# Second attention by products of its weights with keys and values, made in other stages

### What does this kernel compute?

```python
q = (text_hidden @ Wq).reshape(B, T_text, N_HEADS, HEAD_DIM).transpose(0, 2, 1, 3)
k = (vision_tokens @ Wk).reshape(B, T_vis, N_KV_HEADS, HEAD_DIM).transpose(0, 2, 1, 3)
v = (vision_tokens @ Wv).reshape(B, T_vis, N_KV_HEADS, HEAD_DIM).transpose(0, 2, 1, 3)
k = jnp.repeat(k, GROUPS, axis=1)
v = jnp.repeat(v, GROUPS, axis=1)
scores = jnp.einsum('bhtd,bhsd->bhts', q, k) / scale
scores = jnp.where(mask, scores, -jnp.inf)
attn = jax.nn.softmax(scores, axis=-1)
out = jnp.einsum('bhts,bhsd->bhtd', attn, v)
out = out.transpose(0, 2, 1, 3).reshape(B, T_text, N_HEADS * HEAD_DIM)
return out @ Wo
```

### What does the change do?

The scores are computed as x times A, with A = Wq times the keys of a head, and the layer's sum as probabilities times B, with B = the values times Wo of a head. A and B depend only on the context and the weights. With them the kernel makes 40 products ("folds", each one bank of 512 columns in f32): 4 for the keys, 16 for A, 4 for the values, 16 for B. Eight stand in the first attention's prologue, 16 in its units, 4 in the norm behind it, 5 in the experts' mix, 4 in the next norm, 3 in the second attention. ScalarE and DVE copy them out of PSUM.

The second attention now has 8 turns of 4 heads of one batch, 11 steps. A turn's scores are a mask product in bf16 and two f32 products of 512 columns; the maxima and exponentials read PSUM. Its mix is four f32 products of 256 columns straight into the layer's sum. Queries, high and low parts, the score copy and the projection are gone. The loads are in another order (ctx second; the experts' weights wait for the first attention's twelfth fold), 6 chunks of the gated weights instead of 5 are rounded in the second attention, the angles are computed with fewer instructions, three of the units' low parts go from DVE to GpSimd, and buffers share memory.

```diff
+HEADS = 4
+QUARTERS = H1 // HEADS
+SCORED = NB * QUARTERS
+N_KEYS, N_A, N_VALUES, N_B = KV1 // 2, KV1 * DK, KV1 // 2, KV1 * NB
+A_AT, VALUES_AT, B_AT = N_KEYS, N_KEYS + N_A, N_KEYS + N_A + N_VALUES
+IN_PROLOGUE, IN_ROPE, IN_NORM1, IN_MOE, IN_NORM2 = (range(a, b) for a, b in ((0, 8), (8, 24), (24, 28), (28, 33), (33, 37)))
+IN_SCORES = range(37, N_FOLDS)
...
-            rope.multiply(pe)
-            vis.keys(pe)
-            moe.multiply(pe)
-            vis.values(pe)
-            vis.multiply(pe)
+            rope.multiply(pe, fold)
+            for n in IN_NORM1:
+                fold.multiply(pe, n)
+            moe.multiply(pe, fold)
+            for n in IN_NORM2:
+                fold.multiply(pe, n)
+            vis.multiply(pe, fold)
...
+            t.ps.wait_filled(sp, ("fold", VALUES_AT - 1))
+            w1_at, w2_at = MOE["w1"][0], MOE["w2"][0]
             load(t.moe[:, 0:w1_at], a["moe"][:, 0:w1_at], "moe_front_loaded")
...
+class Fold:
...
+    def multiply(self, pe, n):
...
+        o = ps.claim(pe, ("fold", n))
...
+        elif n < VALUES_AT:
...
+            for r in range(REP):
+                at = (REP * g + r) * D + k * P
+                last = pe.matmul(o[:, r * T:(r + 1) * T], t.wq_t[:, at:at + P], t.kv1[:, g, :], start=True, stop=True)
+        else:
...
+            last = pe.matmul(o[:], t.kv1[:, g, b * P:(b + 1) * P], t.wo[half][:, h:h + REP, :].rearrange("p h d -> p (h d)"),
+                             start=True, stop=True)
+        ps.fill(last, ("fold", n))
...
-        warm(pe, t, WARM)
+        fold.multiply(pe, 0)
+        fold.multiply(pe, 1)
         self.turn(pe, 0)
+        fold.multiply(pe, 2)
         self.turn(pe, 1)
+        fold.multiply(pe, 3)
...
+            if n < N_UNITS:
+                fold.multiply(pe, IN_ROPE[n])
             if n >= self.LAG:
                 self.mix(pe, n - self.LAG)
...
+    FOLDS_ON_ACT = (0, 1, 3, 5, 7, 9, 11, 13, 15)
...
+            if n in self.FOLDS:
+                fold.multiply(pe, IN_MOE[self.FOLDS.index(n)])
             pe.wait_ge(sem("hidden_gated"), n + 1)
...
+    def scores(self, pe, n):
...
+        pe.matmul(o[:], t.ones16[:], t.mask_bias[:, b].rearrange("p h n -> p (h n)"), start=True, stop=False)
+        for k in range(DK):
+            ps.wait_emptied(pe, ("fold", A_AT + (2 * j + 1) * DK + k))
+            last = pe.matmul(o[:], self.xt[b][:, k * P:(k + 1) * P],
+                             t.a[:, k, b, j * HEADS:(j + 1) * HEADS, :].rearrange("p h n -> p (h n)"), start=False, stop=k == DK - 1)
...
+        for h in range(HEADS):
+            last = pe.matmul(o[:, 0:D], self.pt[n % self.NT][:, h * P:(h + 1) * P], t.b[j][:, b, h, :],
+                             start=j == 0 and h == 0, stop=j == QUARTERS - 1 and h == HEADS - 1, skip_group_check=True)
...
+        for s in range(SCORED):
+            self.maxima(dve, s)
+            for i in chunks.at_step(s):
+                chunks.round(dve, i)
+            self.reciprocals(dve, s)
```

More of the change, by code:

```diff
@@ L75 @@
 CHUNK = GATED_COLS // CHUNKS
+RAW_EARLY = 6
 FRONT = dict(wq=(0, DK * D), wkv=(DK * D, 2 * D), wout=(DK * D + 2 * D, DK * D))
@@ L86 @@
 VIS, at_ = {}, 0
-for name_, n_ in (("wk", KV1 * P), ("wv", KV1 * P), ("wq", DK * H1 * P), ("wo", H1 * D)):
+for name_, n_ in (("wk", KV1 * P), ("wv", KV1 * P), ("wq_t", H1 * D), ("wo", H1 * D)):
     VIS[name_] = (at_, n_)
@@ L188, in program @@
         ("warm", 0): [0], ("warm", 2): [2], "ct": [7], "qk": [2, 3], "v": [6], "xt": [4, 5], ("kt", 1): [4], ("qt", 1): [5], "kt": [0], "qt": [1],
-        "top": [2, 3], "score": [4, 5], "mix": [6, 0, 1], "neg": [7], "at": [7], "proj": [0, 1],
-        "xt1": [4], "h": [5], "router": [4], "hid": range(4), "gate_t": [5], "wide": [4, 5], "acc": [4], "sum": range(6, 8)})
-    t.x = [sb(f"x{i}", [P, NB, D], F32) for i in range(5)]
+        "top": [2, 3], "score": [4, 5], "mix": [6, 1], "neg": [7], "at": [7], "proj": [0, 1],
+        "xt1": [4], "h": [5], "router": [4], "hid": range(4), "gate_t": [5], "wide": [4, 5], "acc": [4], "sum": range(6, 8),
+        ("xt2", 0): [5], ("xt2", 1): [4], "s1": range(3), "t1": [3, 4],
+        **{("fold", n): [banks[n % len(banks)]] for banks, stage in (([7, 6], IN_PROLOGUE), ([0, 7], IN_ROPE), ([2, 3], IN_NORM1), ([5], IN_MOE),
+                                                                    ([0, 1, 2, 3], IN_NORM2), ([5], IN_SCORES)) for n in stage}})
+    x = sb("x", [P, NB, D], F32)
+    t.x = [x] * 5
     t.xb = sb("x_plus_bias", [P, NB, D], F32)
+    t.xn = [sb("x_normal", [P, NB, D], F32)] * 4
     t.ctx = sb("ctx", [P, NB, C], F32)
@@ L198, in program @@
     t.pos = sb("pos", [P, NB, 2], F32)
-    t.mask = sb("mask", [P, NB * P], U8)
+    t.mask = sb("mask", [1, NB * P], U8)
+    t.mask_bias = sb("mask_bias", [1, NB, HEADS, P], BF16)
+    t.ones16 = sb("ones16", [1, P], BF16)
+    with ExitStack() as stack:
+        moe_front = MoeFront(sb_of(stack))
     t.front = sb("front", [P, FRONT_COLS], F32)
     with ExitStack() as stack:
-        t.vis_parts = {(name, part): [stack.enter_context(nc.sbuf_tensor(f"{name}_{part}{i}", [P, DK * REP * P], F32R)) for i in range(VIS_PARTS)]
-                       for name in ("wq", "wo") for part in ("high", "low")}
+        t.wk = sb_of(stack)("wk", [P, KV1 * P], F32)
+        t.wq_t = sb_of(stack)("wq_t", [P, H1 * D], F32)
+        rotation = Rotation(sb_of(stack))
     t.moe = sb("moe", [P, MOE_COLS], F32)
-    t.vis = sb("vis", [P, VIS["wq"][0]], F32)
+    t.raw_late = sb("gated_raw_late", [P, (CHUNKS - RAW_EARLY) * CHUNK], F32)
+    sb("moe_room", [P, 34 * 256 - MOE_COLS - (CHUNKS - RAW_EARLY) * CHUNK], F32)
+    t.a = sb("queries_by_keys", [P, DK, NB, H1, P], F32)
     with ExitStack() as stack:
         t.rope_blocks = [stack.enter_context(nc.sbuf_tensor(f"blocks{g}", [P, GUNITS, PER, P], F32R)) for g in range(GROUPS)]
-    t.vis_qo = sb("vis_qo", [P, VIS_COLS - VIS["wq"][0]], F32)
+    with ExitStack() as stack:
+        gated = Gated(t, sb_of(stack))
+    t.b = [sb(f"values_by_out{j}", [P, NB, HEADS, D], F32) for j in range(QUARTERS)]
+    with ExitStack() as stack:
+        rotation.stack = [stack.enter_context(nc.sbuf_tensor(f"stack{b}", [P, 2 * H0, SLOT], F32R)) for b in range(NB)]
+    t.wo = [sb(f"wo{i}", [P, H1 // 2, D], F32) for i in range(2)]
+    with ExitStack() as stack:
+        t.wv = sb_of(stack)("wv", [P, KV1 * P], F32)
+        t.kv1 = sb_of(stack)("vision_keys_values_t", [P, KV1, T], F32)
+    t.gated = sb("gated_weights", [P, GATED_COLS], BF16)
     t.rows = sb("rows", [P, ROW_COLS], F32)
@@ L235, in program @@
     with ExitStack() as stack:
[L236 to L241, removed]
+        rope = RopeAttention(t, sb_of(stack), rotation)
+    t.raw = sb("gated_raw", [P, RAW_EARLY * CHUNK], F32)
     with ExitStack() as stack:
-        moe = Experts(t, sb_of(stack))
+        chunks = GatedWeights(t, sb_of(stack))
+    wide = sb("gates_spread", [P, E, T], F32)
     with ExitStack() as stack:
         vis = VisionAttention(t, sb_of(stack))
-    with ExitStack() as stack:
-        gated = Gated(t, sb_of(stack))
+    moe = Experts(t, sb, moe_front, wide)
+    fold = Fold(t)
     with nc.Block(no_gpsimd_drain=True) as block:
@@ L269, in _ @@
                 load(t.front[:, at:at + n], a["front"][:, at:at + n], name + "_loaded")
+            at, n = VIS["wk"]
+            load(t.wk[:], a["vis"][:, at:at + n], "wk_loaded")
+            at, n = VIS["wq_t"][0], HEADS * D
+            for i in range(QUARTERS):
+                load(t.wq_t[:, i * n:(i + 1) * n], a["vis"][:, at + i * n:at + (i + 1) * n], f"wq_t_loaded{i}")
+            at, n = VIS["wv"]
+            load(t.wv[:], a["vis"][:, at:at + n], "wv_loaded")
             at, n = FRONT["wout"]
@@ L272, in _ @@
             load(t.rows[:], a["rows"].to_broadcast([P, ROW_COLS]), "rows_loaded")
+            load(t.mask[:], a["mask"].rearrange("(o b) k -> o (b k)", o=1), "mask_loaded")
             load(t.bias[:], a["bias"], "bias_loaded")
@@ L294, in _ @@
             t.on_act = act
[L295 to L299, removed]
+            rope.activate(act, fold)
+            for n in IN_NORM1:
+                fold.out(act, n)
+            moe.activate(act, chunks, fold)
+            for n in IN_NORM2:
+                fold.out(act, n)
+            vis.activate(act, chunks, fold)
             gated.activate(act)
@@ L312, in _ @@
         def _(dve):
-            rope.vector(dve)
+            rope.vector(dve, fold)
             moe.vector(dve, chunks)
@@ L342, in constants @@
     pool.memset(t.rope_blocks[1][:].bitcast(F32), 0.0).then_inc(t.sem("blocks_cleared1"), 1)
+    pool.memset(t.ones16[:], 1.0).then_inc(t.sem("mask_bias_ready"), 1)
+    pool.wait_ge(t.sem("mask_loaded"), 16)
+    pool.tensor_scalar(t.mask_bias[:], t.mask[:].rearrange("p (b k) -> p b k", k=P).unsqueeze(2).to_broadcast([1, NB, HEADS, P]),
+                       BIG, -BIG, ALU.mult, ALU.add).then_inc(t.sem("mask_bias_ready"), 1)
 def layer_norm(dve, t, x, xn, s_ready, wait):
```

(191 more changed lines are left out.)

314 lines of the change are left out of this document (85 added, 229 removed).

### Where does the old version spend its time?

One profiled execution on the slowest core, in us unless ns is written; L12 is line 12 of the kernel. 1 busy time (PEld: TensorE's weight loads), 2 busy tenths in 40 slices (PEclk: granted clock), 3 DMA queues, 4 the chain that ended last, 5 costly groups with the idle time before them and its releaser, 6 DMA issues.

```text
span 176.4 us, 2661 instructions; the slowest of 8 cores (171.3 to 176.4 us)
## 1 busy us (share of the span) xinstructions
PE 142.5 (81%) x916; PEld 121.0 (69%) x916; DVE 122.0 (69%) x244; ACT 100.2 (57%) x233; POOL 68.6 (39%) x108
## 2 busy tenths in 40 slices
PE   7199669879899989999989997847999459789622
PEld 7188448657898867788855996736998349589410
DVE  6307797985747325399988365598698788963892
ACT  3033698836696359995127758818746446413901
POOL 2685629985522180000009219554455057001000
PEclk9858999955555899999999999996999988999995
DMA  3879930000006989940000000000000000000001
GB/s 88 248 196 333 351 142 0 0 2 6 0 0 238 349 271 275 345 189 4 0 0 0 2 0 4 2 0 0 0 4 0 0 0 0 4 0 0 0 0 59
DMA packets 2718, 13.72 MB, mean 78 GB/s; under 512 B 777, under 2 KB 1554, under 8 KB 2194
## 3 DMA queue, kind: packets, MB, share of 16 engines
q1 hardware_dynamic: 2706, 13.56, 23.8%
HBM read 13.30 MB, written 0.26 MB: 77 GB/s over the span
## 4 chain that ended last, share of the span: by engine, by line
PE 37%; DVE 33%; ACT 17%; issue 6%; DMA 4%; SPq 1%; POOL 0%; DVEq 0%; ACTq 0%
ACT vision_probs L1315 6%; PE bank L948 5%; PE bank L935 5%; PE bank L373 4%; PE bank L545 4%; DMA ctx<-in_ctx 4%; DVE gated_raw L1444 3%; DVE top L840 3%; DVE vision_top L1352 3%; DVE vision_top L1350 2%; DVE vision_scores L1345 2%; DVE gated_weights L1446 2%; ACT blocks L662 2%; PE bank L1176 2%; DVE w_room L1401 2%
## 5 line engine op out<-in xcount | busy, mean ns | idle before, releaser
L1315 ACT ACTIVATE vision_probs<-vision_scores,vision_top 128x128 f32<-128x128 f32 x32 | 12.4, 390 | 15.8 <-DVE vision_top L1352 15.8
L366 POOL TENSOR_TENSOR ln_rstd<-ln_var,minus_half 128x2 f32<-128x2 f32 x4 | 2.8, 707 | 45.6 <-DVE ln_var L356 45.6
L373 PE MATMUL bank<-ones 128*128 128x128 f32 x100 | 15.7, 318 | 1.2 <-DVE ones L765 1.0
L373 PEld LDWEIGHTS bank<-ones 128*128 128x128 f32 x100 | 14.7, 230 | 2.0 <-DVE ones L765 1.0
L545 PE MATMUL bank<-q_t,blocks 128*128 128x128 f32 x64 | 14.7, 370 | 1.2 <-ACT q_t L647 1.2
L1168 POOL TENSOR_TENSOR wq_low<-vis_qo,wq_high 128x512 fp32r<-128x512 f32 x8 | 10.3, 1298 | 11.5 <-ACT wq_high L1162 11.5
L1333 POOL TENSOR_TENSOR vision_probs<-vision_probs,vision_den 128x512 f32<-128x512 f32 x8 | 8.3, 1039 | 15.1 <-DVE vision_den L1360 15.1
L545 PEld LDWEIGHTS bank<-q_t,blocks 128*128 128x128 f32 x64 | 12.7, 276 | 1.6 <-ACT q_t L647 1.6
L1265 PE MATMUL bank<-attention_t,vision_values 128*128 128x256 f32 x32 | 10.4, 457 | 3.8 <-DVE attention_t L1380 3.8
L840 DVE TENSOR_REDUCE top<-bank 128x4 f32<-128x512 f32 x16 | 10.6, 685 | 3.9 <-PE bank L523 3.9
L759 POOL TENSOR_TENSOR probs_lo<-probs,probs_hi 128x512 f16<-128x512 f32 x8 | 9.3, 1177 | 7.8 <-ACT probs_hi L634 7.8
(11 more groups left out here) (223 smaller groups left out, 417.6 us busy)
## 6 DMA issues: line engine op xcount, KB each, us to landing
vis_qo<-in_vis SPq DMA_DIRECT2D x1, 4096.0 KB, 16.6
gated_raw<-in_gated SPq DMA_DIRECT2D x1, 3072.0 KB, 18.2
moe<-in_moe SPq DMA_DIRECT2D x1, 2688.0 KB, 18.5
vis<-in_vis SPq DMA_DIRECT2D x1, 1024.0 KB, 11.3
front<-in_front SPq DMA_DIRECT2D x3, 256.0 KB, 6.6
moe<-in_moe SPq DMA_DIRECT2D x1, 520.0 KB, 11.7
rows<-in_rows SPq DMA_DIRECT2D x1, 388.0 KB, 7.3
x<-in_x SPq DMA_DIRECT2D x1, 256.0 KB, 2.9
```

The lines of the kernel that those rows point to most:

```text
L373: last = pe.matmul(o[:, 0:P], t.ones[:], t.ones[:], start=True, stop=True)
L1315: act.activation(self.pr[g % self.NP][:, n, :], self.sm[g % self.NS][:, n, :], ACT.Exp, scale=SCALE1, bias=self.top[:, g, n:n + 1], accum_ ...
```

### What were the times without the change?

| | |
|---|---|
| median of 3 runs | 177.21 us (177.06 to 178.47) |
| the profiled execution's own time | 178.21 us |
| its span, slowest core (all: 171.3 to 176.4) | 176.4 us |
| granted clock, by core | 0.853 to 0.897 |
| busy, PE / DVE / ScalarE / GpSimd | 142.5 / 122.0 / 100.2 / 68.6 us |
| HBM read | 13.30 MB |

### Faster or slower?

The kernel now needs 10.2% more time.

The changed kernel takes 195.5 us (median of 4 runs) where the kernel before takes 177.13 us on the same chip: 1.102 times as long (95% interval 1.095 to 1.109). The forecast was 169 us, so both its direction and its range missed.

A forecast was written before the change was run, and what follows sets the result against it. The prediction took PE, at about 4.5 us a turn, to bound the second attention. Sum: 177.2 - 19 + 4 + 1 + 7 - 1 = about 169 us, 8 times in 10 between 161 and 176 us.

The forecast's parts named there:

- 19 us gained in the second attention: Second attention: stage falls from 60.5 us to about 41.5 us, and the mask's 1.3 us goes too; 19 us saved.
- 4 in the experts: Experts' mix, where PE runs without a gap: five folds add 4 us.
- 1 in the prologue: Prologue: six copies on ScalarE's chain, less a moved table load, add 1 us.
- 6 in the first attention: First attention: 16 folds add 14 us PE work, full clock takes back half; 7 us more, 1 less in projection.
- the slowest engine as the pace of a turn: Second attention: PE at about 4.5 us a turn sets the pace, over DVE's 3.8 and ScalarE's 3.1.
- the wide products keep PE's clock up: First attention: wide f32 products keep PE off half clock, taking back half of the folds' 14 us.
- The products in the norms took the place of others: Norms: folds there replace the vision keys and values, with no time added to the sum.
- The strongest way to the other side: First attention stays at half clock, folds cost 1.7 us, it grows 27 us: about 189 us; slower by over 1%: 0.08.

### Why was the prediction wrong?

The prediction said: faster, 169 us, from 19 us gained in the second attention and 11 us paid elsewhere (4 in the experts, 1 in the prologue, 6 in the first attention). Measured were 195.5 us against 177.13 us before.

**The main cause: a ring between DVE and ScalarE in the second attention.** The prediction took the slowest engine as the pace of a turn (PE at 4.5 us, DVE 3.8, ScalarE 3.1) and so let DVE's 2.5 us of weight rounding run beside the exponentials. That step failed. In the changed kernel the scaling that feeds this rounding stands behind the same turn's exponentials in ScalarE's program, and the reciprocals and next maxima stand behind the rounding in DVE's. So the times of both engines add: 6.77 us a turn, and the norm with the second attention shrank by 5.3 us, not by 19. Moving the scaling ahead of the exponentials, which changes no work, brought the kernel from 195.5 to 178.9 us; a turn fell to 4.39 us, all of it PE, and the stage to 44.6 us, 21.4 us below the kernel before. From the norm's end to the layer's sum it then took 40.9 us, where the prediction had 41.5 us. The term of 19 us was thus right for the work and wrong for the order, and this order makes 16.6 us of the 18.4 us by which the kernel was slower: with the scaling moved it is at 1.012 of the one before.

The order was not new. The kernel before had it too: in its trace a step of the second attention with a chunk of weights took 7.97 us and the next one without 4.51 us, along exponentials, scaling, rounding and maxima. The prediction saw that the chain before went round these engines with none of them full, and still took it that after the change the fullest engine would set the pace. No run moves the scaling in the kernel before, so it stays open how much of the 21.4 us that kernel could have had without the new products.

The Trainium skill, page PSUM — Partial Sum Buffer, section Engine vs sequencer instructions, says that the queues of ScalarE, VectorE and GpSimd are strictly first in, first out. The trace of the changed kernel agrees: DVE waited 17.2 us in six turns for the scaling, while reciprocals stood behind it that needed only the exponentials.

**Unforeseen: a wait for the mask on GpSimd.** The prediction gave the prologue 1 us more; the first unit's scores came 6.5 us later. GpSimd stood idle for 7.49 us for a load that landed late, with the first attention's value parts behind it. With the mask's bias made after the first attention, scores began 3.2 us earlier; alone this brought the kernel from 195.5 to 192.8 us, and beside the moved scaling from 178.9 to 175.4 us. PE's clock on the slowest core was 0.50 from 25 to 30 us in the changed kernel and 1.00 with the bias moved; how much of the 3.2 us is clock, no run separates. The other 3.3 us lie in a prologue that had eight of the 40 new products (the folds) and its own reorderings; the chain there goes over folds and copies, but no run separates them.

**Right: the wide products keep PE's clock up.** The first attention ran at half clock before (granted clock 0.50 at 40 to 45 us) and at 1.00 there with the folds. With both moves made and the products of 12 folds cut from 256 to 8 columns, which leaves out most of A and keeps the rest, the clock was 0.50 again from 35 to 65 us, and the kernel took 181.76 us instead of 175.4 us, slower with less work. The Trainium skill, page TensorE: Matmul & The Clock Gate, section What's actually happening, says that activity releases the throttle, which otherwise stands. The traces agree in so far as the clock fell when columns were taken away; the profile's busy time does not tell the two kernels apart, since PE was busy 5.00 us of 5 at 40 to 45 us in both.

**Mis-sized: the folds in the first attention's units.** They were priced as PE work alone, 7 us less 1 us behind them; the stretch from the first scores to the end of the projection grew from 32.6 to 43.3 us, by 10.7 us. Left out of the sum were the copies out of PSUM and the waits for them. With the scaling and the mask's bias moved, the stretch is still 43.3 us. With only 32 of 512 columns copied in 12 of the folds it is 39.2 us, and with the same 12 products made but copied by nobody 35.4 us. Of these 7.9 us some 6.5 us are copies and handovers, since on the cores whose clock stayed at 1.00 the stretch took 41.9 us with them and 35.3 to 35.4 us without; the other 1.4 us are a fall of the clock to 0.66 at 55 to 60 us on the slowest core. The 35.4 us are 2.8 us over the kernel before, for 12 uncopied wide products and four copied folds of the values, at a mean clock of 1.00 against 0.63. So the 6 us for PE's work were too high and the copies and handovers, 6.5 us, were not in the sum at all. The mix of the units also lost one of its three banks to the folds; this was not tried by itself, and neither were the other changes to the units, such as the low parts moved to GpSimd.

**Nearly right: the experts and the norms.** Five folds among the experts were to cost 4 us and the stage grew by 4.7 us; in its chain each fold took 0.86 us, the price in the forecast. The products in the norms took the place of others as foreseen (3.5 us for 3.6).

The strongest way to the other side, as the prediction named it, was a half clock in the first attention, 189 us. The kernel did end on that side, but by none of that mechanism.

### What carries over to other kernels?

Before taking the fullest engine as the pace of a pipelined step, follow the programs of the engines in their order: if A feeds B's long task behind A's own wait for B, the two add. The trace of the kernel before can show it: here its steps with a chunk of weights took 7.97 us and one without 4.51 us, on engines that were not full. An independent task belongs ahead of the wait, and a consumer's latency-critical small steps ahead of its long one; GpSimd's wait for late data belongs behind what the next stage needs. Work put into another stage is paid in copies and bank handovers too (here 6.5 us for 12 folds, more than the 2.8 us that stayed without them), so price those as well.

### What did the runs show of the hardware that was not expected?

Taking PE work away can cost more time than it saves. Twelve folds' products cut from 256 to 8 columns (and four others left whole) took the granted clock in the first attention from 1.00 to 0.50 at 35 to 55 us and the kernel from 175.4 to 181.76 us, though PE's busy time there hardly changed (4.38, 5.00 and 4.84 us of each 5 against 4.43, 5.00 and 4.65 us). That the clock might fall was expected; that the kernel would end slower than with all the work was not.
